# New places for the small stages of an attention and expert kernel, and decay sums without a negated copy

### Which function is being tuned?

```python
q, k, v = x @ Wq.T, x @ Wk.T, x @ Wv.T          # 8 heads of 128
g = -softplus(x @ Wg.T + bg)                     # decay of a token, by head
lam = softplus(x @ Wdl.T + Lparam)               # 12 level weights, by head
G = cumsum(g, axis=1)
scores = einsum('bthd,bshd->bhts', q, k) / sqrt(128)
decay = exp(where(t >= s, G[t] - G[s], -inf))
A = scores * decay * lam[t, level(t - s)]        # level: log2 of the distance
out = einsum('bhts,bshd->bthd', A, v) @ Wo.T + x
x = x0 + layernorm(out)                          # x is layernorm(x0)
gate = softmax(layernorm(x) @ fWg + fbg)         # the two largest kept, normalised
x = x + sum over experts of gate_e * (layernorm(x) @ We_e.T + be_e)
```

### What was edited?

The tables of places get other numbers, for the pieces within a head (the tables from `U_AT` to `V_LOW`) and for the stages of a batch (`PE_MORE`, `DVE_MORE`, `ACT_MORE`, `POOL_MORE`). The decay sums read the unnegated logits from `z`, and the sign is put in when the sums are copied out of PSUM; the copy `gd` and its semaphore are gone. The rows of level weights are loaded as before, by 32 transfers for each head.

```diff
--- before.py
+++ after.py
@@ -183,43 +183,42 @@
 NGATE = 18
 CHAIN_TILE = 6
 
-U_AT = {0: 0, 3: 1, 5: 2, 7: 3}
-FAR_AT = {10: 0}
-B_AT = {15: 0}
-S_AT = {32: 0}
-C_OUT = {33: 0}
-X_AT = {43: 0}
-Q_AT = {5: 0, 21: 1}
-V_AT = {11: 0, 23: 1, 40: 2, 46: 3}
-Q_OUT = {8: 0, 21: 1}
-V_HIGH = {8: 0, 26: 1, 38: 2, 44: 3}
-V_LOW = {17: 0, 31: 1, 41: 2, 52: 3}
-
-
-PE_MORE = {9: [('Y', 0)], 37: [('Y', 1)], 76: [('T', 0)], 85: [('Z', 0)], 96: [('T', 1)], 124: [('X', 0)],
-           133: [('Z', 1)], 139: [('X', 1)], 144: [('L', 0)], 182: [('H', 0)], 198: [('G', 0)], 205: [('H', 1)],
-           215: [('EL', 0)], 224: [('H', 2)], 240: [('H', 3)], 241: [('EL', 1)], 242: [('H', 4)], 256: [('H', 5)],
-           265: [('H', 6)], 279: [('H', 7)], 289: [('H', 8)], 303: [('H', 9)], 327: [('H', 12)], 329: [('H', 10)],
-           336: [('H', 11)], 348: [('H', 13)], 354: [('H', 14)], 376: [('H', 15)]}
-DVE_MORE = {5: [('t_stat', 2)], 16: [('t_stat', 1), ('t_stat', 0), ('t_stat', 3), ('stat1', 1)], 27: [('o', 1)],
-            44: [('stat1', 0)], 54: [('stat1', 2), ('stat1', 3)], 82: [('t_low', 0)], 83: [('z', 0)],
-            84: [('stat2', 0)], 88: [('stat2', 1)], 92: [('stat2', 2)], 100: [('stat2', 3)], 111: [('t_low', 1)],
-            128: [('x_low', 0)], 142: [('z', 1)], 144: [('x_low', 1)], 145: [('gate', 0)], 151: [('gate', 1)],
-            180: [('softplus', 0)], 182: [('gate', 2)], 183: [('softplus', 1)], 184: [('guard', 0)],
-            191: [('gate', 3)], 195: [('up', 0)], 202: [('sums', 0)], 208: [('log', 0)], 212: [('up', 1)],
-            220: [('log', 1)], 224: [('l_low', 0)], 225: [('up', 2)], 237: [('decay', 0), ('up', 3)],
-            241: [('up', 4)], 243: [('l_low', 1)], 260: [('up', 5)], 275: [('up', 6)], 279: [('up', 7)],
-            293: [('up', 8)], 316: [('up', 9)], 331: [('up', 10)], 334: [('up', 11)], 336: [('up', 12)],
-            346: [('up', 13)], 354: [('up', 14)], 378: [('up', 15)], 383: [('o', 0)]}
-ACT_MORE = {11: [('y', 0)], 47: [('y', 1)], 50: [('t_apply', 0)], 58: [('t_apply', 1)], 59: [('t_apply', 3)],
-            67: [('t_apply', 2)], 75: [('t_high', 0)], 96: [('t_high', 1)], 113: [('apply2', 0)],
-            118: [('x_high', 0)], 122: [('apply2', 3)], 129: [('x_high', 1)], 143: [('abs', 0)], 145: [('num', 0)],
-            150: [('exp', 0)], 170: [('ln', 0)], 191: [('lnl', 0)], 217: [('l_high', 0)], 237: [('l_high', 1)],
-            239: [('ek', 0)]}
-POOL_MORE = {5: [('t_dev', 0)], 44: [('xb', 0)], 52: [('dev1', 0), ('apply1', 1)], 57: [('apply1', 0)],
-             60: [('apply1', 2), ('apply1', 3)], 62: [('scale', 0)], 66: [('scale', 1)], 68: [('xb', 1), ('add', 0)],
-             73: [('add', 1)], 89: [('dev2', 0), ('apply2', 1)], 115: [('apply2', 2)], 274: [('total', 0)],
-             285: [('base', 0)], 372: [('total', 1)], 377: [('base', 1)]}
+U_AT = {0: 0, 3: 1, 5: 2, 8: 3}
+FAR_AT = {8: 0}
+B_AT = {21: 0}
+S_AT = {30: 0}
+C_OUT = {31: 0}
+X_AT = {41: 0}
+Q_AT = {8: 0, 21: 1}
+V_AT = {6: 0, 20: 1, 36: 2, 45: 3}
+Q_OUT = {12: 0, 24: 1}
+V_HIGH = {5: 0, 24: 1, 31: 2, 44: 3}
+V_LOW = {14: 0, 29: 1, 41: 2, 52: 3}
+
+
+PE_MORE = {4: [('Y', 0)], 33: [('Y', 1)], 59: [('T', 0)], 87: [('Z', 0)], 93: [('T', 1)], 118: [('Z', 1)],
+           128: [('X', 0)], 136: [('X', 1)], 144: [('L', 0)], 192: [('H', 0)], 197: [('G', 0)], 202: [('H', 1)],
+           213: [('H', 2)], 230: [('EL', 0)], 235: [('H', 3)], 240: [('EL', 1)], 244: [('H', 4)], 256: [('H', 5)],
+           273: [('H', 6)], 281: [('H', 7)], 291: [('H', 8)], 304: [('H', 9)], 321: [('H', 12), ('H', 10)],
+           328: [('H', 11)], 339: [('H', 13)], 352: [('H', 14)], 368: [('H', 15)]}
+DVE_MORE = {0: [('t_stat', 2)], 1: [('t_stat', 1)], 3: [('t_stat', 0)], 13: [('stat1', 1), ('t_stat', 3)],
+            21: [('o', 1)], 30: [('stat1', 0)], 42: [('stat1', 2)], 51: [('stat1', 3)], 64: [('t_low', 0)],
+            92: [('z', 0)], 93: [('stat2', 0), ('stat2', 1)], 97: [('stat2', 2)], 100: [('stat2', 3)],
+            110: [('t_low', 1)], 126: [('z', 1)], 130: [('x_low', 0)], 133: [('x_low', 1)], 147: [('gate', 0)],
+            150: [('gate', 1)], 165: [('gate', 2)], 181: [('gate', 3)], 185: [('softplus', 0)],
+            186: [('softplus', 1)], 190: [('up', 0)], 195: [('guard', 0)], 203: [('sums', 0)], 206: [('up', 1)],
+            213: [('log', 0)], 218: [('log', 1)], 228: [('up', 2)], 232: [('l_low', 0)], 236: [('decay', 0)],
+            240: [('up', 3)], 242: [('l_low', 1)], 244: [('up', 4)], 259: [('up', 5)], 274: [('up', 6)],
+            284: [('up', 7)], 298: [('up', 8)], 304: [('up', 9)], 324: [('up', 10)], 332: [('up', 11)],
+            340: [('up', 12)], 341: [('up', 13)], 353: [('up', 14)], 371: [('up', 15)], 383: [('o', 0)]}
+ACT_MORE = {8: [('y', 0)], 32: [('t_apply', 0)], 36: [('y', 1)], 47: [('t_apply', 1)], 54: [('t_apply', 3)],
+            56: [('t_apply', 2), ('t_high', 0)], 107: [('t_high', 1)], 112: [('apply2', 0)], 122: [('x_high', 0)],
+            123: [('apply2', 3), ('x_high', 1)], 132: [('abs', 0)], 145: [('num', 0)], 159: [('exp', 0)],
+            171: [('ln', 0)], 198: [('lnl', 0)], 217: [('l_high', 0)], 239: [('l_high', 1)], 328: [('ek', 0)]}
+POOL_MORE = {23: [('t_dev', 0)], 41: [('xb', 0), ('dev1', 0)], 43: [('apply1', 1), ('apply1', 0)],
+             54: [('apply1', 2)], 55: [('apply1', 3)], 60: [('scale', 0)], 75: [('scale', 1), ('xb', 1)],
+             78: [('add', 0)], 82: [('add', 1)], 93: [('dev2', 0)], 103: [('apply2', 1)], 121: [('apply2', 2)],
+             268: [('total', 0)], 301: [('base', 0)], 374: [('total', 1)], 376: [('base', 1)]}
 TOKEN_PIECES = ("T", "Z", "G", "EL")
 AUX_KINDS = ("q", "v", "S", "Y", "T", "Z", "X", "L", "G", "EL", "H")
 
@@ -331,7 +330,6 @@
         z = z_all[:, :, 0:NLOG]
         lz = sb("lz", [P, NC, NLOG])
         el_far = lz[:, :, :].rearrange("p i n -> p (i n)")[NB_AT:NE_ROWS, 0:NF]
-        gd = sb("gd", [P, NC, H])
         sums = sb("sums", [P, 3, NC, H])
         run = sb("run", [P, NC, H])
         run_far = sb("run_far", [P, NS, H])
@@ -392,7 +390,7 @@
         q_hi_done, v_hi_done, v_full_done = sem("q_hi_done"), sem("v_hi_done"), sem("v_full_done")
         o_done, y_done, y_base, ready = sem("o_done"), sem("y_done"), sem("y_base"), sem("ready")
         aux_full, aux_free = sem("aux_full"), [sem(f"aux_free{k}") for k in range(2)]
-        t = {k: sem(f"t_{k}") for k in ("x_in st mv ve rs sh xn0 xn1 xt hi abs exp ln lam g lamc sums run run_far bias ek lnl ell el_far el_hi "
+        t = {k: sem(f"t_{k}") for k in ("x_in st mv ve rs sh xn0 xn1 xt hi abs exp ln lam lamc sums run run_far bias ek lnl ell el_far el_hi "
                                         "el_lo stored").split()}
         e = {k: sem(f"e_{k}") for k in ("x_in xb st1 mv1 ve1 rs1 r0 r1 x1 st2 mv2 ve2 rs2 ms2 sh2 x20 x21 hi gate gexp gates "
                                         "chain total last h_full h_act h_chain side").split()}
@@ -1193,7 +1191,6 @@
 
                 def guard(b):
                     dve.wait_ge(t["lam"], 2 * (b + 1))
-                    dve.tensor_scalar(gd[:, :, :], z[:, :, LV * H:NLOG], -1.0, None, ALU.mult).then_inc(t["g"], 1)
                     dve.tensor_scalar(z[:, :, 0:N_LEV], z[:, :, 0:N_LEV], 1e-19, None, ALU.max).then_inc(t["lamc"], 1)
 
                 by_head = sums[:, :, :, :].rearrange("p k i h -> p k h i")
@@ -1202,8 +1199,8 @@
                     piece = ("G", b, 0)
                     k = b % 2
                     wait_full(dve, piece)
-                    dve.tensor_copy(sums[:, :, :, :].rearrange("p k i h -> p (k i h)"),
-                                    bank(piece)[:, 0:3 * NC * H]).then_inc(freed(piece), 1)
+                    dve.tensor_scalar(sums[:, :, :, :].rearrange("p k i h -> p (k i h)"), bank(piece)[:, 0:3 * NC * H],
+                                      -1.0, None, ALU.mult).then_inc(freed(piece), 1)
                     wait_taken(dve, piece)
                     dve.tensor_scalar(bias[k][:, :, 0:NC], by_head[:, 0], -1.0, -FLOOR, ALU.mult, ALU.min).then_inc(t["bias"], 1)
                     dve.tensor_scalar(run[:, :, :], sums[:, 0], FLOOR, None, ALU.max).then_inc(t["run"], 1)
@@ -1681,8 +1678,8 @@
 
                 def decay_sums(b):
                     o = claim(("G", b, 0))
-                    pe.wait_ge(t["g"], b + 1)
-                    gv = gd[:, :, :].rearrange("p i h -> p (i h)")
+                    pe.wait_ge(t["lam"], 2 * (b + 1))
+                    gv = z[:, :, LV * H:NLOG]
                     for f, lhs in enumerate((c("tri"), c("suf"), onesq[:, :])):
                         last = pe.matmul(o[:, f * NC * H:(f + 1) * NC * H], lhs, gv, start=True, stop=True)
                     last.then_inc(aux_full, 1)
```

### Where does the old version spend its time?

One profiled execution on the slowest core, in us unless ns is written; L12 is line 12 of the kernel. 1 busy time (PEld: TensorE's weight loads), 2 busy tenths in 40 slices (PEclk: granted clock), 3 DMA queues, 4 the chain that ended last, 5 costly groups with the idle time before them and its releaser, 6 DMA issues.

```text
span 1443.1 us, 31450 instructions
## 1 busy us (share of the span) xinstructions
PE 1314.4 (91%) x10278; PEld 1142.2 (79%) x10278; DVE 1088.0 (75%) x2732; ACT 1111.0 (77%) x3270; POOL 797.4 (55%) x956
## 2 busy tenths in 40 slices
PE   5699899989998899889999899998999889989987
PEld 4588788878887788777888788887888778868874
DVE  4757766787877877678776887778787787768777
ACT  3589888887788768888788877888778876877742
POOL 2244458644585446843568344874458544584563
PEclk9899999999999999999999999999999999999999
DMA  5311122112121122111221112211222112211200
GB/s 175 110 43 49 43 76 65 36 42 58 56 71 45 44 74 67 40 36 42 72 71 48 39 40 70 71 36 42 57 56 71 44 44 60 62 53 29 66 8 15
DMA packets 125724, 80.37 MB, mean 56 GB/s; under 512 B 50568, under 2 KB 115322, under 8 KB 125434
## 3 DMA queue, kind: packets, MB, share of 16 engines
q1 hardware_dynamic: 124472, 77.85, 20.0%
q10 hardware_dynamic: 1090, 0.51, 0.1%
HBM read 67.64 MB, written 10.09 MB: 54 GB/s over the span
## 4 chain that ended last, share of the span: by engine, by line
PE 44%; DVE 16%; ACT 15%; POOL 9%; SPq 7%; issue 5%; DMA 3%; ACTq 0%; POOLq 0%; DVEq 0%
PE o_ps L1606 9%; ACT w_all L846 6%; PE s_ps L1526 4%; PE s_ps L1528 4%; PE s_ps L1527 4%; PE aux L1526 4%; POOL a_lo_all L694 3%; PE l_ps L1549 3%; SPq L458 3%; PE aux L1528 3%; PE aux L1527 3%; SPq L471 2%; DVE a_all L1152 2%; DMA late<-in_L_attn_x 2%; ACT a_hi L894 2%
## 5 line engine op out<-in xcount | busy, mean ns | idle before, releaser
L694 POOL TENSOR_TENSOR a_lo_all<-a_all,a_hi 128x256 fp32r<-128x256 f32 (+2 forms) x576 | 579.4, 1018 | 543.6 <-ACT a_hi L894 542.8
L1152 DVE TENSOR_TENSOR a_all<-s_ps,w_all 128x512 f32<-128x512 f32 (+3 forms) x768 | 364.3, 484 | 184.1 <-PE s_ps L1528 120.7
L894 ACT ACTIVATE a_hi<-a_all 128x256 fp32r<-128x256 f32 (+2 forms) x576 | 307.9, 543 | 196.6 <-DVE a_all L1152 194.7
L846 ACT ACTIVATE w_all<-l_ps,bias 128x128 f32<-128x128 f32 x1589 | 438.6, 391 | 15.4 <-PE l_ps L1549 14.0
L1606 PE MATMUL o_ps<-a_hi,v_all 128*128 128x256 f32 (+2 forms) x1152 | 406.3, 361 | 7.7 <-POOL a_lo_all L694 7.4
L1606 PEld LDWEIGHTS o_ps<-a_hi,v_all 128*128 128x128 f32 x1152 | 221.4, 192 | 24.5 <-DVE q_lo L1091 5.9
L1526 PE MATMUL s_ps<-q_hi,xt_hi 128*128 128x256 f32 (+2 forms) x576 | 215.8, 375 | 7.8 <-DVE a_all L1152 6.6
L1528 PE MATMUL s_ps<-q_hi,xt_lo 128*128 128x256 f32 (+2 forms) x576 | 198.3, 344 | 0.0
L1527 PE MATMUL s_ps<-q_lo,xt_hi 128*128 128x256 f32 (+2 forms) x576 | 197.8, 343 | 0.0
L1606 PE MATMUL o_ps<-a_lo_all,v_all 128*128 128x256 f32 (+2 forms) x576 | 196.2, 341 | 0.0
L1526 PEld LDWEIGHTS s_ps<-q_hi,xt_hi 128*128 128x128 f32 x576 | 110.9, 192 | 18.7 <-DVE a_all L1152 10.5
(11 more groups left out here) (260 smaller groups left out, 2667.8 us busy)
## 6 DMA issues: line engine op xcount, KB each, us to landing
far<-ef_scratch SPq DMA_DIRECT2D x64, 320.0 KB, 3.6
rb<-eb_scratch SPq DMA_DIRECT2D x1016, 0.8 KB
farther<-ef_scratch SPq DMA_DIRECT2D x64, 192.0 KB, 3.3
ra<-ea_scratch SPq DMA_DIRECT2D x508, 4.0 KB, 2.0
rc<-ea_scratch SPq DMA_DIRECT2D x508, 4.0 KB, 1.6
mt<-m_scratch SPq DMA_DIRECT2D x62, 128.0 KB, 3.5
nt<-n_scratch SPq DMA_DIRECT2D x62, 128.0 KB, 3.4
tx<-in_L_attn_x SPq DMA_DIRECT2D x9, 512.0 KB, 5.6
```

Source lines behind the costliest of these rows:

```text
L694: pool.tensor_tensor(a_lo[r][:, 0:t1 - t0], a[r][:, 0:t1 - t0], a_hi[r][:, 0:t1 - t0].bitcast(F32), ALU.subtract).then_inc(a_lo_done, 1)
L846: last = act.activation(w[k][:, W_AT[j] + d, :].rearrange("p (f c) -> p f c", f=2), l_tiles[:, :, :, i - i0], ACT.Exp, bias=bias[b % 2][:, ...
L894: act.activation(a_hi[r][:, 0:t1 - t0], a[r][:, 0:t1 - t0], ACT.Copy).then_inc(a_hi_done, 1)
L1152: dve.tensor_tensor(a[(n * NG + g) % NA][:, 0:t1 - t0], s_ps[:, g % 2, 0:t1 - t0], w[n % 2][:, at:at + (t1 - t0) // P, :].rearrange("p i n ...
```

### How fast was the old version?

| quantity | value |
|---|---|
| median of 3 runs | 1439.96 us (1435.28 to 1445.64) |
| the profiled execution, its own time | 1444.92 us |
| its span | 1443.1 us |
| mean granted clock of TensorE | 0.977 of full speed |
| busy TensorE, VectorE, ScalarE, GpSimd | 91%, 75%, 77%, 55% |
| chain of waits by engine | TensorE 44%, VectorE 16%, ScalarE 15%, GpSimd 9% |

### Faster or slower?

The edit saved 2.4% of the run time.

The kernel after the change takes 1407.59 us (median of 4 runs, 1405.15 to 1410.37) against 1440.9 us for the kernel before (4 runs, one more than in the table above): 33.3 us or 2.3% faster by these medians. The ratio is 0.9764, with a 95% interval of 0.9734 to 0.9795. The profiled execution took 1405.15 us, with a span of 1403.3 us.

The account below looks back on a forecast made before the run. TensorE was taken to bound the kernel nearly everywhere. Shorter waits of 10, 9 and at most 2 us made 21 us, about half given back to new collisions, leaving about 10 us: 1430 us, range 1416 to 1445 us.

Parts of the forecast that it names:

- That the time had to come from waits: Whole kernel, mainly between startup and end: the change adds no work, so any gain must come from shortened TensorE waits.
- Half of the bank wait and a quarter of the level wait go, 21 us with GpSimd's part: TensorE's waits: 10 us gained behind value pieces, 9 us at the level bank, at most 2 us from GpSimd's normalisation work.
- bank wait: TensorE waiting for a small-piece bank that VectorE must still take from the value stage: 20.6 us, half expected to go.
- level wait: TensorE waiting for ScalarE's exponentials to clear the level bank: 38.5 us in 38 waits, a quarter expected to go.
- New collisions give back half: Across TensorE's schedule: a released TensorE soon meets the next wait, returning about half of the 21 us.
- That a period's waits of 3.1 and 4.0 us leave little: One whole batch period: bank and level waits are only 3.1 and 4.0 us, supporting a net gain of about 10 us.
- The negated copy is off the path: VectorE's small instruction before the decay sums: TensorE waited for it only once, 2.1 us in the startup.
- The way to a slower end, two expert pieces at one place, 2 us a batch: Expert pieces: shared start, one bank held 19 places; with earlier token pieces, 2 us in each of 7 batches, 1454 us.

### Why was the prediction wrong?

The forecast was 1430 us, about 10 us faster, with 1416 to 1445 us as the range; it was 1407.6 us, 33.3 us faster.

*The main cause of the outcome.* TensorE's long stops in each batch were broken up, above all the one in the fourth head. Before, six middle batches held thirteen waits of TensorE over 1.8 us, 36.2 us in all (counted over the trace); after, none. The largest part found is in the fourth of eight heads, 26.1 us before and 22.2 us after, 3.9 of the 5.7 us that a batch gained. There, before, the gate, softplus and guard steps stood together on VectorE and an early expert piece held the second PSUM bank, so TensorE stopped 3.15 us for a value piece's bank. With these moves alone taken back from the changed kernel, the stop returned (3.3 us) and the time rose from 1407.6 to 1424.7 us, about half of the gain (17.1 us by the medians, 14.7 us by the ratios to the kernel before). That half is shown, and only in company: the same moves made in the kernel before, with the third value piece earlier, took 1441.6 us against 1442.3 us, no gain. The fourth head fell to 22.7 us there, but the fifth grew by 2.3 us and the second by 1.0 us. And not every stop broken up was gained: six of the thirteen, 2.3 to 3.6 us for the level bank, stood in the second head, where shorter waits took their place and TensorE's idle time went only from 2.8 to 2.7 us.

*That the time had to come from waits.* Right for the larger part, but a term was put at nothing: TensorE's own busy time. The six middle batches lost 21.5 us of TensorE's idle time and also 12.6 us of its busy time, with 7623 matmuls in both. Behind the 3.15 us stop of the old kernel the granted clock was 0.51 for the next 3.4 us, and 128x256 matmuls took 0.41 us in place of 0.28. All six stops of 3.15 us, and ten of the thirteen over 1.8 us, were followed by such a stretch; the kernel after has two stretches left. In the second and third heads of the old kernel a batch with such a stretch had 1.1 to 1.6 us more busy time than one without, so eight fewer make 9 to 13 us, an estimate from these heads. Such a stop is paid twice, and the forecast priced it once. That the stops caused all of the slow clock isn't shown: the two stretches left had no wait over 0.4 us in the 4 us ahead of them.

*Half of the bank wait and a quarter of the level wait go, 21 us with GpSimd's part.* This sizing is the step of the sum that failed. The bank wait fell from 20.6 to 5.1 us, the level wait from 38.5 to 13.3, GpSimd's from 7.4 to 1.7: 46.4 us, over twice the 21. The level wait was sized worst, 25.2 us in place of 9; the bank wait gave 15.5 in place of 10. The fractions had no row behind them. With the half that came back, this sizing makes 14.9 us of the miss in the profiled span, and the busy time put at nothing the other 14.9 us. Which move shortened the level wait isn't isolated: with all places within a head put back it was 2.4 us in a batch period, 1.2 us in the kernel after and 4.0 us before.

*New collisions give back half.* Right as a share: idle time fell by 24.9 us of the 46.4, so 46% came back, mostly as the scores' wait for VectorE, 6.6 to 29.3 us, in pieces of at most 2.1 us. With 24.9 us of idle and 14.9 us of busy time the profiled span fell by 39.8 us; the median over runs fell by 33.3 us.

*That a period's waits of 3.1 and 4.0 us leave little.* Wrong in what it was taken to show. The 3.1 us was one single stop, behind which the slow clock stood; what it cost couldn't be read from its own length.

*The negated copy is off the path.* Right in the time, and partly by luck: with the copy alone left out the kernel took 1440.95 us against 1441.6 us, a ratio of 0.9985 (0.9963 to 1.0007). The reason given, that TensorE waited for the copy only once, didn't see that it stood ahead of the step that ended the 3.15 us stop, with 1.14 us a batch. What saved the forecast is that the step behind it, the guard, then took 1.47 us in place of 0.51, so VectorE freed the bank only 0.1 us sooner.

*Two queues to one bank.* The forecast looked at VectorE alone for the value pieces. With VectorE's gate, softplus and guard steps alone moved out of the way, a stop of 2.7 us stayed and the time was 1439.5 us: VectorE then waited 1.5 us for ScalarE's copy of the same value piece, which stood behind a table load of 1.28 us and had itself become later by that move. With the third value piece alone started and copied earlier, a stop of 2.23 us stayed, and the time was 1436.2 us.

*The way to a slower end, two expert pieces at one place, 2 us a batch.* It didn't come: the seventh head, where they are, grew by 0.7 us, and TensorE has no idle time there. A loss of another kind does lie in these tables: with the batch tables new and those within a head old the kernel took 1478.9 us, 38 us over before, and the second and fifth heads grew most, by 2.9 and 2.8 us.

*What stays open.* The other half of the gain isn't assigned to single moves, and the new places within a head weren't tried with the old ones of the batch stages. The earlier places of the token stage's last steps are worth some 5 us in the changed kernel (1412.5 us without them, with intervals that overlap), but with them added to the moves of the fourth head the old kernel ended at 1452.6 us. The effects of such moves don't add up.

### What carries over to other kernels?

Look for single long stops of TensorE and not only for totals: count with each the slower matmuls behind it, where the granted clock of the stretch behind it shows them, and ask what wait comes next when the stop is gone. Before moving work off one engine, list every queue that leads to the same buffer; if two are late, relieving one gains little, and relieving both may hand the stop to the next stage. Places in a schedule of several engines are worth what they are worth together: a part of this retimed set cost 38 us where the whole gained 33.

### What did the runs show of the hardware that wasn't expected?

Some small VectorE instructions took several times as long beside a GpSimd instruction. The copy `gd<-z` of 128x64 elements took 194 ns at the start, with no GpSimd instruction beside it, and 1137 ns in the median of its eight executions in the kernel before. In the fifth batch it ran at 813.46 us for 1.14 us, inside this stretch of GpSimd (kernel before, timeline; three instructions, the first of them 1.44 us long):

```profile
813.11 3.51 POOL L694 TENSOR_TENSOR a_lo_all<-a_all,a_hi 128x512 fp32r<-128x512 f32 x3 [1.68 <-ACT a_hi L894]
```

In the kernel after, two gate products that take 0.22 us elsewhere took 1.35 and 1.21 us under such a stretch. The Trainium skill ("SBUF — State Buffer", SBUF: two separate sides) says that the two engines share a pair of ports, which GpSimd's instruction, or one of VectorE in some of its modes or with two inputs in SBUF, holds to its end while the other is blocked; these durations agree: the copy ended 0.05 us after the first of the three GpSimd instructions. So moving a small step changes not only its place but its length, and removing one doesn't give back the length that the profile shows: with this copy of 1.14 us left out, the next instruction, the guard, took its place beside GpSimd and 1.47 us in place of 0.51. The stretch isn't what made the difference in time: summed over the span, VectorE's instructions exceed the shortest of their kind by 62.8 us before and 62.7 us after.
